# A mask added by four strip products, and index products moved ahead of the scores, in a sparse attention loop

## The chip, the core and the metric

The kernel runs on one core of a Trainium2 chip. The metric is the device time of one execution in microseconds (us). Work is done by five engines that run side by side and wait for one another through semaphores: TensorE (PE; its weight loads are listed as PEld), VectorE (DVE), ScalarE (ACT), GpSimd (POOL, here the issuer of gathers) and SyncE (SP, the issuer of most other DMAs). TensorE writes into PSUM, eight banks of 128 x 512 floats.

## The reference, cut to what matters

The program is a block of three layers on x of 2 x 1024 tokens of width 128: half a step of a small attention and mixture-of-experts layer, then sparse latent attention, then the first layer again. The change lies in the middle one:

```python
q_i = (x @ idx_wq).reshape(B_, L_, N_IDX_HEAD, D_HEAD)      # 4 index heads of 64
k_i = x @ idx_wk
s_i = jax.nn.relu(jnp.einsum('bthd,bsd->bths', q_i, k_i))
I = jnp.einsum('bths,h->bts', s_i, idx_w)
I = jnp.where(local[None], jnp.inf, I)                      # the last 64 positions always
I = jnp.where(causal[None], -jnp.inf, I)
_, idx = jax.lax.top_k(I, kk)                               # kk = 96
...
scores = (jnp.einsum('bhld,bhlkd->bhlk', q_c, k_c) + jnp.einsum('bhld,blkd->bhlk', q_r, key_r)) * scale
attn = jax.nn.softmax(scores.astype(jnp.float32), axis=-1).astype(v.dtype)
out = jnp.einsum('bhlk,bhlkd->bhld', attn, v)
```

Each token attends to its 64 local positions and to 32 that the index scores select.

## The kernel before, in words

Sparse attention works in 128 blocks of 16 tokens. The rows of a block are 128: four groups of 4 tokens x 8 heads. Scores of a block are a PSUM tile of 128 x 256: the left half is against 128 neighbouring keys, the right half against the selected keys. For the selected keys each group of 4 tokens has keys of its own (4 x 32 columns), so the right half is made by four products, each into 32 partitions of the tile, that is in 32 columns of TensorE's array (a strip). A table of masks in bf16 (maskb, five variants) is then added by one more product with the identity over the whole tile: outside the local window, and where the selected key belongs to another token of the group, a large number is added. The signs are turned, so a row's minimum takes the place of its maximum.

Blocks come in the order far, far, near, near. For a block of a far tile the selected key rows are gathered from memory by GpSimd, four gathers per block, two blocks at a time, hence bursts of eight; GpSimd waits until a block has been mixed before it fills that buffer again. Near blocks take their keys from a table on chip by products with one-hot matrices (L1121).

TensorE's order of one iteration i is written out by hand: `pe_turned(i)` turns the softmax weights of block i (L1149, for near blocks also L1152); `pe_keys(i + 3)` brings the keys of a later block (L1115 for far blocks, L1121 for near ones); `pe_scored(i + 2)` makes the scores (L1134 full array, L1137 strips, L1140 mask); then come index products of a later tile, if the table INDEX has any for i (L1102 for scores, L1096 to turn the list of selected indices); and `pe_mixed(i)` multiplies weights and values (L1165, L1168), in strips again. Before mixing TensorE waits for ScalarE's copy of the turned weights (L1388).

VectorE does, per iteration, the reciprocal of the row sums (L1836), the key product that rotates (L1822), the row minimum (L1831), the one-hot matrices (L1814), and steps of the top-32 selection (L1768, L1799 to L1803). ScalarE does the copy of the turned weights (L1388), the scaling (L1401), the exponential (L1395), and last the reading of index products (L1366, for the last head followed by a scaling pass, L1369). Index products use PSUM banks 0 and 1 in turn, so each waits (`ix_out`) until ScalarE has emptied the bank of the one before the last; for the last head that is after L1369. The list of indices is turned once VectorE has written it (`far_ready`).

Of the kernel before, what the change touches and what calls it, by code (L numbers as in the profile page):

```python
# [16 lines left out]
P = 128  # L17
# [15 lines left out]
STRIP = 32  # L33
# [14 lines left out]
NB = B * L // BT  # L48
GB = BT // 4
# [185 lines left out]
def build(nc, ins, const_ap, rot_ap, mask_ap, out):  # L235
# [10 lines left out]
    with ExitStack() as ctx:  # L246
# [3 lines left out]
        def sem(name):  # L250
            return ctx.enter_context(nc.semaphore(name))
# [11 lines left out]
        ident_b = sb("ident_b", [P, P], BF16)  # L263
# [35 lines left out]
        maskb = sb("maskb", [P, 5, 2 * P], BF16)  # L299
# [149 lines left out]
        gt_done, gts_ready, s_done, min_ready, pb_ready = (sem(n) for n in ("gt_done", "gts_ready", "s_done", "min_ready", "pb_ready"))  # L449
# [521 lines left out]
        def pe_sel(pe):  # L971
# [5 lines left out]
            for k in range(2):  # L977
                for j in range(NH // 2):
                    o = (k + 1) * NH * DH + j * P
                    m = pe.transpose(bank[5][:, (4 * k + j) * DC:(4 * k + j + 1) * DC], RAW[0:DC, o:o + P], ident[0:DC, 0:DC])  # L980
# [5 lines left out]
            for h in range(NH):  # L986
                r, j = slice((h % 2) * DH, (h % 2 + 1) * DH), h // 2
                m = pe.matmul(bank[4][h % 4 * DC:(h % 4 + 1) * DC, h // 4 * D:(h // 4 + 1) * D], UVT[r, j, :], WOUT[r, j, :],
                              start=True, stop=True)
# [5 lines left out]
            for n in range(8):  # L995
                pe.matmul(bank[n][:, :], WIQ[:, (n % 2) * P:(n % 2 + 1) * P], XT[:, (n // 2) * BANK:(n // 2 + 1) * BANK],
                          start=True, stop=True).then_inc(qi_done, 1)
# [4 lines left out]
            for q in range(4):  # L1002
                pe.wait_ge(qi_ready, 5 + q)
                for t in range(4):
                    m = pe.matmul(bank[4 + q][:, t * P:t * P + ROWKV], XT[:, (4 * q + t) * P:(4 * q + t + 1) * P], WKV[:, :],
                                  start=True, stop=True)
# [47 lines left out]
            for i in range(NB):  # L1054
                pe_turned(pe, i)
                if i + 3 < NB:
                    pe_keys(pe, i + 3)
                if i + 2 < NB:
                    pe_scored(pe, i + 2)
                for u in INDEX:  # L1060
                    if u[0] == i:
                        pe_index(pe, u)
                pe_mixed(pe, i)

            for gq in range(NG):
                if gq % (NG // B) == 0:
                    pe.wait_ge(oa_moved[gq // (NG // B)], 16 * NH * TB)
                for t in range(4):
                    tile = 4 * gq + t
                    for x in range(NH * DC // P):  # L1070
                        m = pe.matmul(bank[gq][:, t * P:(t + 1) * P], OAX[:, x, tile * P:(tile + 1) * P], MO[:, x, :],
                                      start=(x == 0), stop=(x == NH * DC // P - 1))
# [14 lines left out]
        def pe_index(pe, unit):  # L1087

            _, s, half, h = unit
            v = IX_AT[s, half, h]  # L1090
            if v >= 2:
                pe.wait_ge(ix_out, v - 1)
            o = bank[v % 2]
            if half is None:
                pe.wait_ge(far_ready, s // 2 + 1)
                pe.transpose(o[0:NSEL, 0:P], bidf[:, s // 2 % 2, :], ident).then_inc(ix_done, 1)  # L1096
                return
            tile = tile_of(s)
            b = tile // TB
            r = slice((h % 2) * DH, (h % 2 + 1) * DH)  # L1100
            lo, hi = half * BANK, min(scores_of(s), (half + 1) * BANK)
            pe.matmul(o[:, 0:hi - lo], QI[r, h // 2, tile * P:(tile + 1) * P], KI[r, b * L + lo:b * L + hi],  # L1102
                      start=True, stop=True).then_inc(ix_done, 1)
# [21 lines left out]
        def pe_scored(pe, x):  # L1125

            q, far, tile, k = place(x)
            if x >= 2:
                pe.wait_ge(pb_ready, x - 1)
            o = bank[2 + x % 2]  # L1130
            b, w0 = tile // TB, tile % TB * P + (LW if k >= 4 else 0)
            pe.wait_ge(qs_ready, x // 2 + 1)
            qs = QS[x // 2 % 2][:, x % 2 * P:(x % 2 + 1) * P]
            pe.matmul(o[:, 0:P], qs, KL[:, b, w0:w0 + P], start=True, stop=True)  # L1134
            pe.wait_ge(gts_ready, x + 1)
            for g in range(GB):
                pe.matmul(o[g * STRIP:(g + 1) * STRIP, P:2 * P], qs[:, g * STRIP:(g + 1) * STRIP],  # L1137
                          GTS[x % 3][:, g * P:(g + 1) * P], start=False, stop=True, skip_group_check=True)
            v = 4 if tile % TB == 0 and k < 4 else k % 4
            pe.matmul(o[:, 0:2 * P], ident_b[:, :], maskb[:, v, :], start=False, stop=True, skip_group_check=True).then_inc(s_done, 1)  # L1140

        def pe_turned(pe, x):

# [12 lines left out]
        def pe_mixed(pe, x):  # L1156

            q, far, tile, k = place(x)
            j, slot = x // 4, x % 4
            pe.wait_ge(pts_ready, x + 1)  # L1160
            if slot == 0 and j >= 4:
                pe.wait_ge(oa_ready, j - 3)
            o = bank[7][j % 4 * DC:(j % 4 + 1) * DC, slot * P:(slot + 1) * P]
            pts = PTS[x % 2]
            pe.matmul(o, KVS[:, tile, 2 * DR:ROWKV] if k >= 4 else KV64[:, tile, :], pts[:, 0:P], start=True, stop=True)  # L1165
            for g in range(GB):
                rows = G[(8 * q + k) % GR][:, g, 2 * DR:ROWKV] if far else pts[:, 2 * P + g * DC:2 * P + (g + 1) * DC]
                m = pe.matmul(o[:, g * STRIP:(g + 1) * STRIP], rows, pts[:, P + g * STRIP:P + (g + 1) * STRIP],  # L1168
                              start=False, stop=True, skip_group_check=True)
            m.then_inc(ob_done, 1)  # L1170
# [770 lines left out]
```

## Time and profile before

| | |
|---|---|
| median of 3 runs | 1865.69 us (1857.95 to 1869.09) |
| profiled execution | 1860.69 us, its span 1858.5 us |
| mean granted TensorE clock | 0.863 |
| TensorE busy | 1487.1 us, 80% of the span |
| VectorE busy | 1244.1 us, 67% |
| ScalarE busy | 995.5 us, 54% |
| GpSimd busy | 443.5 us, 24% |
| chain that ended last | PE 49%, DVE 12%, ACT 10%, another core or an unknown queue 6% |

The shares are means over stages with different limits; the first and last thirds of the span are the other two layers. Matmuls overlap, so their durations do not add up; the distance between their starts tells how fast they follow. "Remote" and "an unknown queue" are what the trace says of a wait whose semaphore update comes at a time that no engine's instruction ends. The number behind "<-" is the idle time of that engine just before the instruction.

### The profile page before, as it was taken

How to read it: one execution, taken by the hardware profiler on the slowest of the kernel's cores; microseconds unless marked ns; L12 is line 12 of the kernel's file. 1: busy time of each engine (PE TensorE's matmuls, PEld its weight loads, DVE VectorE, ACT ScalarE, POOL GpSimd, SP SyncE). 2: the span in 40 equal slices, each digit the busy share in tenths (PEclk: the TensorE clock that was granted, in tenths of full speed). 3: DMA queues.
4: the chain of work that ended last, by engine and by line, in shares of the span. 5: the costliest groups of instructions: out<-in, count | busy, mean ns of one | idle time of the engine just before them, and what ended most of it. 6: DMA issues, size and time to landing. Idle time of an engine off the chain costs nothing.

```text
span 1858.5 us, 32128 instructions
## 1 busy us (share of the span) xinstructions
PE 1487.1 (80%) x10708; PEld 948.7 (51%) x10708; DVE 1244.1 (67%) x2575; ACT 995.5 (54%) x1800; POOL 443.5 (24%) x751
## 2 busy tenths in 40 slices
PE   3699997899958365978878888888469999779995
PEld 2455554577744112555545455556335555457774
DVE  3678885677784657676666676644358788467777
ACT  2366665588846342434444445334226666468884
POOL 4122222000010500434444344441412232200000
PEclk8699998799977556988878889688769999879998
DMA  5211100112111233111121111120221111011110
GB/s 154 71 48 42 44 30 2 58 68 68 56 40 60 68 87 86 55 27 55 30 69 56 31 50 54 31 64 18 86 86 47 48 47 30 2 58 68 68 57 23
DMA packets 63686, 99.67 MB, mean 54 GB/s; under 512 B 20011, under 2 KB 43507, under 8 KB 61494
## 3 DMA queue, kind: packets, MB, share of 16 engines
q1 hardware_dynamic: 53910, 80.42, 13.9%
q0 software_dynamic: 8192, 16.79, 3.5%
q8 instruction: 73, 1.20, 0.3%
q10 hardware_dynamic: 1456, 0.80, 0.2%
q14 instruction: 55, 0.45, 0.1%
HBM read 73.39 MB, written 10.69 MB: 45 GB/s over the span
## 4 chain that ended last, share of the span: by engine, by line
PE 49%; DVE 12%; ACT 10%; issue 8%; another core or an unknown queue 6%; DMA 5%; DVEq 4%; SPq 2%; ACTq 1%; POOL 0%; POOLq 0%
PE twin L967 9%; PE twin L957 6%; PE twin L814 5%; PE twin L792 4%; PE twin L759 4%; PE twin L1121 4%; ACT arena L1188 3%; DMA ffn<-arena 3%; DVEq L1758 3%; ACT experts L1263 2%; PE twin L1149 1%; PE twin L766 1%; PE twin L1137 1%; PE twin L824 1%
## 5 line engine op out<-in xcount | busy, mean ns | idle before, releaser
L1188 ACT ACTIVATE arena<-twin 128x1024 f32<-128x1024 f32 x288 | 293.9, 1023 | 174.3 <-PE twin L792 172.2
L737 POOL DMA_INDIRECT arena<-kv_rows,IDX x256 | 247.9, 968 | 450.0 <-PE twin L1168 314.6
L1444 DVE TENSOR_REDUCE arena<-twin 128x8 f32<-128x1024 f32 (+1 forms) x160 | 195.3, 1225 | 76.8 <-PE twin L759 42.2
L1493 DVE TENSOR_TENSOR experts<-arena,experts 128x512 fp32r<-128x512 f32 x256 | 171.6, 690 | 71.0 <-ACT experts L1263 71.0
L1261 ACT ACTIVATE arena<-twin,bias 128x512 f32<-128x512 f32 x256 | 185.4, 724 | 46.1 <-PE twin L957 46.1
L957 PE MATMUL twin<-experts,experts 128*128 128x512 f32 x768 | 196.4, 402 | 7.6 <-ACT experts L1263 5.7
L759 PE MATMUL twin<-ffn,ffn 64*128 64x128 f32 (+3 forms) x1152 | 155.5, 352 | 49.5 <-DMA arena<-arena 27.4
L1434 DVE TENSOR_REDUCE arena<-twin 128x2 f32<-128x1024 f32 x128 | 153.1, 1222 | 51.4 <-PE twin L759 48.0
L1263 ACT ACTIVATE experts<-twin,bias 128x512 fp32r<-128x512 f32 x256 | 186.8, 730 | 0.0
L967 PE MATMUL twin<-experts,experts 128*128 128x512 f32 x768 | 182.3, 390 | 0.0
L1822 DVE TENSOR_TENSOR HN<-twin,RT 96x512 f32<-96x512 f32 x128 | 87.4, 683 | 139.1 <-remote 71.0
L700 POOL TENSOR_SCALAR_AFFINE_SELECT arena<-arena 128x256 f32<-128x256 f32 x256 | 99.6, 407 | 310.0 <-ACT arena L1188 310.0
L957 PEld LDWEIGHTS twin<-experts,experts 128*128 128x128 f32 x768 | 143.6, 192 | 54.7 <-ACT experts L1263 22.3
L792 PE MATMUL twin<-ffn,ffn 64*128 64x128 f32 (+3 forms) x960 | 149.3, 375 | 26.7 <-DMA ffn<-arena 22.0
L814 PE MATMUL twin<-arena 128*32 128x128 f32 (+3 forms) x1920 | 160.4, 435 | 2.6 <-POOL arena L700 1.6
L967 PEld LDWEIGHTS twin<-experts,experts 128*128 128x128 f32 x768 | 144.2, 188 | 30.6
L634 POOL TENSOR_TENSOR rstd<-vareps,neghalf 128x8 f32<-128x8 f32 x14 | 23.5, 1675 | 547.0 <-DVE vareps L1423 547.0
L759 PEld LDWEIGHTS twin<-ffn,ffn 64*128 64x128 f32 x1152 | 97.0, 202 | 83.5 <-ACT arena L1188 36.1
L1395 ACT ACTIVATE ATT<-twin,col 128x256 f32<-128x256 f32 x128 | 60.6, 473 | 144.7 <-DVE col L1831 128.4
L792 PEld LDWEIGHTS twin<-ffn,ffn 64*128 64x128 f32 x960 | 79.8, 190 | 108.8 <-issue 64.0
L1121 PE MATMUL twin<-XN,arena 128*128 128x512 bf16 x408 | 130.5, 469 | 1.6 <-issue 1.4
L1388 ACT ACTIVATE ATT<-twin 128x384 f32<-128x384 f32 (+1 forms) x128 | 55.6, 434 | 112.4 <-remote 103.2
(257 smaller groups left out, 2293.1 us busy)
## 6 DMA issues: line engine op xcount, KB each, us to landing
arena<-wt_rows SPq DMA_DIRECT2D x16, 1024.0 KB, 4.9
arena<-in_L_ffn_w SPq DMA_DIRECT2D x32, 256.0 KB, 5.2
ffn<-q_rows SPq DMA_DIRECT2D x64, 128.0 KB
ffn<-k_rows SPq DMA_DIRECT2D x64, 128.0 KB
XT<-idx_rows SPq DMA_DIRECT2D x16, 512.0 KB
q_rows<-ffn SPq DMA_DIRECT2D x8, 512.0 KB, 4.9
k_rows<-ffn SPq DMA_DIRECT2D x4, 1024.0 KB, 9.2
arena<-kv_rows,IDX POOLq DMA_INDIRECT x256
```

The source lines that it names most:

```text
L737: pool.indirect_dma_start(G[d % GR][:, g, :], None, kv_rows, bass.IndirectOffsetOnAxis(ap=IDX[:, q, k * GB + g:k * GB + g + 1], axis=0))\
L759: m = pe.matmul(bank[2 * slot + s][:, at * P:(at + blocks) * P], QB[buf][r, q * P:(q + 1) * P], KB[buf][r, k0 * P:(k0 + blocks) * P], star ...
L792: x = pe.matmul(bank[2 * slot + s][:, at * P:(at + 4 - p) * P], KB[buf][r, kc * P:(kc + 1) * P], QB[buf][r, (4 * g + p) * P:(4 * g + 4) * ...
L814: m = pe.matmul(bank[6][r:r + STRIP, p * P:], VS[buf][:, v:v + STRIP], PT[(UNITS * buf + u) % PT_RING][:, s, at * P:(at + 4 - p) * P], sta ...
L957: m = pe.matmul(bank[f][:, :], W1R[buf][w][:, f * P:(f + 1) * P], XR[x][:, tb * BANK:(tb + 1) * BANK], start=((w, x) == pairs[0]), stop=(( ...
L967: m = pe.matmul(bank[4 + k][:, :], W2R[buf][w][:, f, :], H1R[k][x][:, f, :], start=(f == 0 and (w, x) == pairs[0]), stop=(f == FC - 1 and ...
L1121: m = pe.matmul(o[:, :], TAB[part][:, 4 * b + c, :], OH[OH_AT[x][c] % OHR][:, :], start=(c == 0 and part == 0), stop=(c == n - 1 and part ...
L1188: act.activation(PT[(UNITS * buf + u) % PT_RING].rearrange("p s n -> p (s n)"), twin[2 * u % S_RING][:, :], ACT.Exp, scale=float(HD) ** -0 ...
L1261: act.activation(H1[tb % 2][:, f, :], bank[f][:, :], ACT.Gelu_apprx_tanh, bias=bias1[buf][:, f:f + 1])
L1263: act.activation(H1R[tb % 2][0][:, f, :], bank[f][:, :], ACT.Gelu_apprx_tanh, bias=bias1[buf][:, f:f + 1]).then_inc(gelu_done, 1)
L1444: dve.tensor_reduce(to, scores.rearrange("p (s t k) -> p s t k", s=2, t=to.shape[2]), AX_X, ALU.max).then_inc(max_done, 1)
L1493: dve.tensor_tensor(H1R[tb % 2][1][:, f, :], H1[tb % 2][:, f, :], H1R[tb % 2][0][:, f, :].bitcast(F32), ALU.subtract)\
```

## The change: mask products and order

The mask product over the full array becomes four products, each with 32 columns of the identity as weights and all 256 columns of the mask, into the four strips of 32 partitions; only the last one signals. And in an iteration that has index products, these are issued before the scores, not after.

```diff
@@ -1055,11 +1055,11 @@
                 pe_turned(pe, i)
                 if i + 3 < NB:
                     pe_keys(pe, i + 3)
-                if i + 2 < NB:
-                    pe_scored(pe, i + 2)
                 for u in INDEX:
                     if u[0] == i:
                         pe_index(pe, u)
+                if i + 2 < NB:
+                    pe_scored(pe, i + 2)
                 pe_mixed(pe, i)
@@ -1137,7 +1137,10 @@
             v = 4 if tile % TB == 0 and k < 4 else k % 4
-            pe.matmul(o[:, 0:2 * P], ident_b[:, :], maskb[:, v, :], start=False, stop=True, skip_group_check=True).then_inc(s_done, 1)
+            for g in range(GB):
+                m = pe.matmul(o[g * STRIP:(g + 1) * STRIP, 0:2 * P], ident_b[:, g * STRIP:(g + 1) * STRIP], maskb[:, v, :],
+                              start=False, stop=True, skip_group_check=True)
+            m.then_inc(s_done, 1)
```

TensorE's order in an iteration without index products, a near one (twin is PSUM, HN holds the rotated keys, ATT queries and weights, arena the gathered and other work buffers), before:

```order
L1134 MATMUL twin<-arena,ATT 128x128 [waits qs_ready,pb_ready]
L1137 MATMUL twin<-HN,ATT 32x128 [waits gts_ready]
L1137 MATMUL twin<-HN,ATT 32x128 x3
L1140 MATMUL twin<-maskb,ident_b 128x256
L1165 MATMUL twin<-ATT,arena 32x128 [waits pts_ready]
L1168 MATMUL twin<-ATT 32x32 x4
```

The same place in the change:

```order
L1134 MATMUL twin<-arena,ATT 128x128 [waits qs_ready,pb_ready]
L1137 MATMUL twin<-HN,ATT 32x128 [waits gts_ready]
L1137 MATMUL twin<-HN,ATT 32x128 x3
L1141 MATMUL twin<-maskb,ident_b 32x256 x4
L1168 MATMUL twin<-ATT,arena 32x128 [waits pts_ready]
L1171 MATMUL twin<-ATT 32x32 x4
```

One product over 128 output rows has become four over 32; nothing else moved (L1168 and L1171 of the change are L1165 and L1168 of before).

TensorE's order at two consecutive iterations of a far phase, from the last one-hot product of the first to the mixing of the second, before:

```order
L1121 MATMUL twin<-XN,arena 128x512 x2
L1134 MATMUL twin<-arena,ATT 128x128 [waits qs_ready,pb_ready]
L1137 MATMUL twin<-HN,ATT 32x128 [waits gts_ready]
L1137 MATMUL twin<-HN,ATT 32x128 x3
L1140 MATMUL twin<-maskb,ident_b 128x256
L1102 MATMUL twin<-arena 128x512 [waits ix_out] x2
L1165 MATMUL twin<-ATT,arena 32x128 [waits pts_ready]
L1168 MATMUL twin<-ATT,arena 32x32 x4
L1149 MATMUL twin<-const,ATT 128x128 [waits pts_ready,pn_ready]
L1149 MATMUL twin<-const,ATT 128x128
L1115 MATMUL twin<-const,arena 128x128 [waits gathered0,gts_ready]
L1115 MATMUL twin<-const,arena 128x128 x3
```

The same place in the change, to the index products of the second iteration:

```order
L1121 MATMUL twin<-XN,arena 128x512 x2
L1102 MATMUL twin<-arena 128x512 [waits ix_out] x2
L1134 MATMUL twin<-arena,ATT 128x128 [waits qs_ready,pb_ready]
L1137 MATMUL twin<-HN,ATT 32x128 [waits gts_ready]
L1137 MATMUL twin<-HN,ATT 32x128 x3
L1141 MATMUL twin<-maskb,ident_b 32x256 x4
L1168 MATMUL twin<-ATT,arena 32x128 [waits pts_ready]
L1171 MATMUL twin<-ATT,arena 32x32 x4
L1152 MATMUL twin<-const,ATT 128x128 [waits pts_ready,pn_ready]
L1115 MATMUL twin<-const,arena 128x128 [waits gathered0,gts_ready]
L1115 MATMUL twin<-const,arena 128x128 x3
L1102 MATMUL twin<-arena 128x320 [waits ix_out] x2
```

The index products, which wait for ScalarE (`ix_out`), now stand between the keys and the scores, in both iterations, and the mixing follows the mask directly.

## Rows read from the trace of the kernel before

**Rows 1.** Busy time by stretch (PE, PEld, DVE, ACT, POOL, clock, DMA share, GB/s).
```profile
729.00:1297.00 568.00, 474.57 (x4010) 295.93 (x4009) 348.91 (x910) 247.54 (x697) 222.44 (x232) 0.85 0.16 44
...
1262.00:1297.00 35.00, 33.25 (x339) 22.85 (x339) 18.08 (x48) 18.25 (x53) 0.00 (x0) 0.89 0.02 5
```
**Rows 2.** Waits from 729 to 1297 us: us in total, times, longest.
```profile
POOL arena L737 <- PE twin L1168: 314.6, 29, 91.2
...
ACT ATT L1388 <- remote: 103.2, 43, 5.1
DVE HN L1822 <- remote: 71.0, 32, 4.9
...
DVE col L1831 <- remote: 35.9, 16, 4.3
...
PEld twin L1140 <- issue: 29.5, 128, 0.4
```
**Rows 3.** Timeline of GpSimd: start, us, line, operation [idle before <- releaser].
```profile
775.67 0.94 POOL L737 DMA_INDIRECT arena<-kv_rows,IDX  x1 [9.14 <-PE twin L1168]
...
813.89 0.94 POOL L737 DMA_INDIRECT arena<-kv_rows,IDX  x1 [11.00 <-PE twin L1168]
...
832.45 0.94 POOL L737 DMA_INDIRECT arena<-kv_rows,IDX  x1 [8.87 <-PE twin L1168]
```
**Rows 4.** Timelines of TensorE, ScalarE and VectorE in two gather bursts.
```profile
814.94 0.28 PE L1140 MATMUL twin<-maskb,ident_b 128*128 128x256 bf16 x1
...
816.75 0.41 DVE L1831 TENSOR_REDUCE col<-twin 128x1 f32<-128x256 f32 x1
...
818.61 0.28 PE L1140 MATMUL twin<-maskb,ident_b 128*128 128x256 bf16 x1
...
820.99 0.49 ACT L1388 ACTIVATE ATT<-twin 128x384 f32<-128x384 f32 x1 [2.08 <-remote]
...
823.83 0.69 DVE L1822 TENSOR_TENSOR HN<-twin,RT 96x512 f32<-96x512 f32 x1 [4.87 <-remote]
825.33 0.42 DVE L1831 TENSOR_REDUCE col<-twin 128x1 f32<-128x256 f32 x1 [0.81 <-remote]
...
843.88 0.42 DVE L1831 TENSOR_REDUCE col<-twin 128x1 f32<-128x256 f32 x1 [2.92 <-remote]
```
**Rows 5.** Timeline of TensorE at the end of the loop.
```profile
1278.12 0.44 PE L1149 MATMUL twin<-const,ATT 128*128 128x128 f32 x2
1278.40 0.81 PE L1121 MATMUL twin<-XN,arena 128*128 128x512 bf16 x3
...
1279.36 0.43 PE L1137 MATMUL twin<-HN,ATT 128*32 128x128 f32 x8
1279.72 0.28 PE L1140 MATMUL twin<-maskb,ident_b 128*128 128x256 bf16 x1
1279.93 0.41 PE L1165 MATMUL twin<-ATT,arena 128*32 128x128 f32 x2
...
1280.52 0.44 PE L1149 MATMUL twin<-const,ATT 128*128 128x128 f32 x2
```
**Rows 6.** Groups by line, 729 to 1297 us: xcount | busy us, mean ns | idle before.
```profile
L1102 PE MATMUL twin<-arena 64*128 64x512 f32 (+4 forms) x152 | 35.6, 529 | 0.1
```
**Rows 7.** Timeline of TensorE in a far phase with index products.
```profile
773.68 1.13 PE L1102 MATMUL twin<-arena 64*128 64x512 f32 x4
774.74 0.41 PE L1165 MATMUL twin<-ATT,arena 128*32 128x128 f32 x2
...
776.04 0.39 PE L1134 MATMUL twin<-arena,ATT 128*128 128x128 f32 x2
...
776.93 0.82 PE L1102 MATMUL twin<-arena 64*128 64x320 f32 x4
```
**Rows 8.** Timeline of ScalarE in the same far phase.
```profile
774.85 1.26 ACT L1366 ACTIVATE arena<-twin,aw 128x512 f32<-128x512 f32 x2
776.18 0.72 ACT L1369 ACTIVATE arena<-arena,sg 128x512 f32<-128x512 f32 x1
```

## The prediction

> **What bounds the kernel now.** The first view is the busy time by stretch. The change touches only the loop over 128 blocks of sparse attention, from 729 to 1297 us, which is 568 of the 1858.5 us of the span. There TensorE is busy 474.57 us at a mean granted clock of 0.85 [rows 1]. Nothing outside these 568 us should move, and 1% of the whole time, 18.7 us, is 0.15 us for each of the 128 iterations.
>
> The second view is the table of waits. GpSimd waited 29 times for the last product of a mixing step, 314.6 us in all [rows 2]; each of these waits ends with a burst of gathers. The other large waits bear the name "remote": ScalarE 103.2 us before it copies the turned weights, VectorE 71.0 us before the key product and 35.9 us before the row minimum [rows 2].
>
> The third view shows such bursts. GpSimd issues eight gathers, the first at 813.89 us; the next burst begins at 832.45 [rows 3]. Inside it TensorE starts a mask at 818.61. It had turned a block's weights before that, yet ScalarE, which reads them, starts only at 820.99, and VectorE reads the scores under that mask only at 825.33 [rows 4]. The reader is to see that other engines get TensorE's results several microseconds late while gathers run. The lateness ends 825.33 - 813.89 = 11.44 us after the first gather, and in the next burst 843.88 - 832.45 = 11.43 us after it [rows 3, 4]. I take this as a window that the gathers set and that TensorE's order of work does not. 29 windows of 11.4 us are 331 us of the 568; a faster TensorE gains nothing in them.
>
> The fourth view is the end of the loop, where no gathers are left. From 1262 to 1297 us TensorE is busy 33.25 of 35 us [rows 1] and goes from step to step without a gap; an iteration takes 1280.52 - 1278.12 = 2.40 us [rows 5]. Here TensorE is the bound, and I take it to be so in the one iteration before each burst too.
>
> **The mask in strips.** In [rows 5] the eight passes of the score strips start at 1279.36, the mask at 1279.72, mixing at 1279.93: 0.57 us from strips to mixing. The passes are together busy 0.43 us and one lasts about 0.28 (as the mask, whose 0.28 stands there), so the last starts 0.15 us after the first, and the mask 0.21 us after that. The weight side stands idle before each of the 128 masks, 29.5 us in all, 0.23 us each [rows 2]. The mask is a product over the full array between products in 32-column strips, and mixing is in strips again.
> Four mask strips need no change of form. They may follow the score strips as one pass of those follows the other, 0.13 us at most of the 0.15. Their 256 columns of bf16 are half of 512, which follow each other at (0.81 - 0.38)/2 = 0.215 us in the one-hot product [rows 5], so mixing may follow 0.108 us later. New length: 0.15 + 0.13 + 0.108 = 0.39 us against 0.57. I take 0.18 us saved. Bounds: 0.21 us saved if the whole gap ahead of the mask goes; and a loss if the four do not run side by side: 4 x 0.108 = 0.43 in place of 0.108, so 0.71 us, 0.14 us more than now. I take the saving, since the nearest row, the score strips in the same four places, starts eight passes within 0.15 us.
> The Trainium skill ("TensorEngine Tiling (Array Packing)", Instruction Overhead) states about 60 cycles of overhead for each matmul; three products more would by that be an estimated 0.075 us per iteration off the saving. The eight strip passes do not bear that out: 0.15 us over seven steps is 0.02 us each, under 60 cycles even at 2.4 GHz.
>
> **The index products ahead of the scores.** 152 records of the index line, four to a pair of products [rows 6], are 38 iterations with two index products; 7 iterations turn indices instead; 83 have neither. In such a pair's iteration the array changed form ahead of the strips, the mask, the index and the mixing; now it does so ahead of the index, the full scores and the strips. Three changes remain of four, so I take half the saving, 0.09 us.
> The move has a price elsewhere. In the far phase of [rows 7] the index products start at 773.68, right behind the mask, and mixing at 774.74: they take 1.06 us, and now they lie ahead of the scores. VectorE's row minimum, ScalarE's exponential behind it and ScalarE's emptying of the index banks behind that, from 774.85 [rows 8], all come about 1.0 us later. And a new wait appears. The next iteration's index products need the two banks that ScalarE empties, the second only after an extra scaling pass, which ends at 776.18 + 0.72 = 776.90 [rows 8]. Before, they started at 776.93 [rows 7], just after. Now that pass ends near 777.95, while TensorE, whose scores began at 776.04, would be at the index products near 776.25. So it stands some 1.7 us, with the scores, the mask and mixing queued behind, and with the 0.8 us of the index products themselves [rows 7] those scores come 2.5 us late. But the gather window that began at 775.67 [rows 3] hides most of it.
> There are six such far phases in the loop, of four iterations each (24 of the 38; the other 14 are seven pairs of the near tiles). I put the part that outlives the window at 0.7 us each, between 0 (all hidden) and 2.5 + 1.0 us. The near pairs I put at nothing: at 816.75 the row minimum ran 1.8 us after its mask began at 814.94 [rows 4], since VectorE was still selecting, and that slack covers their shorter index products; where the cover goes a pair costs up to 1 us, 7 us in all. The turning of indices waits for VectorE's list and now has the scores behind it; but the reader of those scores is VectorE itself, which does the list first, so nothing; without that cover, the 0.4 us that the mask's step lasts, seven times.
> The moved products issue no DMA and pass no queue of SP or GpSimd. 768 more TensorE instructions (3 products, a weight load and a product each, 128 times) stand against 8019 in the loop [rows 1]; no wait in [rows 2] is for code, so nothing.
>
> **The sum.** At the end of the loop 35 / 2.4 = 14 iterations x 0.18 = 2.5 us. Bursts follow every fourth mixing; of the 29 iterations before them 13 hold index products. So 16 x 0.18 = 2.9 us and 13 x 0.09 = 1.2 us. Against it 6 x 0.7 = 4.2 us. Net 2.4 us less. The profiled execution took 1860.69 us (span 1858.5), so 1858.3; the median of the three runs, 1865.69, is 5.0 us above that execution, so the forecast for a median is 1863 us. The three runs differ by 0.6%; a change within 1% counts as none.
>
> **Rivals.**
> *The saving counts everywhere.* If the window is not fixed but each result waits its turn, every iteration gains: 83 x 0.18 + 45 x 0.09 = 19 us, and a result that gets out ahead of each window could double it: 1828 to 1847 us. For it: inside the window results come out one by one, at 820.99, 823.83 and 825.33 [rows 4]. Against it: two windows of one length to 0.01 us. Chance 0.21.
> *The index products block the scores, and it is slower.* This is the wait for ScalarE's banks, paid in full: 6 x 3.5 = 21 us, and the near pairs 7 us, less the 6.6 us gained: 1887 us. It decides from the point where ScalarE's scaling pass ends after TensorE has finished the next keys, and where the window ends later when TensorE is late. For it: the margin of 0.03 us between 776.90 and 776.93 [rows 7, 8]. Against it: the window. Chance 0.14.
> *The strips do not run side by side*, so the change does not do what it says. The 43 TensorE-bound iterations lose 0.14 us in place of the gain: 6 us, plus 4.2 us: 1876 us. Chance 0.05.
> The forecast, a small gain and a small loss that nearly cancel, has 0.60; its own range is 1852 to 1873 us.
>
> **How the numbers follow.** The range 1842 to 1884 takes in the forecast's, the third rival, and the nearer parts of the first two. Faster by over 1%: the first rival, 0.21. Slower by over 1%: the second, 0.14. The rest, 0.65, is no change.
>
> **What would show it.** Right: the weight side's idle time before the mask falls from 29.5 us to a few; 0.39 us from strips to mixing; windows that still end 11.4 us after the first gather; in far phases index products that wait a microsecond or more for ScalarE, with late scores behind them. Wrong: windows whose length moves with TensorE's order, mask strips 0.1 us apart, or a loop longer or shorter than 568 us by more than 12 us.

## The result and the profile after

The changed kernel takes 1872.67 us (median of 16 runs, 1862.29 to 1883.77) where the kernel before, on the same chip, takes 1859.82 (16 runs): a ratio of 1.0057, 95% interval 1.0034 to 1.008. By the ratio that is some 10 us slower, by the medians 12.9; the forecast was 2.4 us faster. The time lies in the range and within 1%, but it moved the other way.

The profiled execution has a span of 1875.2 us (1858.5 before). The first view is the busy time by stretch, with the columns of [rows 1]; the stretch is the loop, from its first mask to its last:

```profile
733.23:1309.70 576.47, 468.82 (x4347) 309.05 (x4336) 348.73 (x906) 242.30 (x692) 225.76 (x232) 0.83 0.16 44
```

The same stretch of the kernel before:

```profile
730.22:1291.88 561.66, 469.39 (x3959) 291.97 (x3956) 347.38 (x906) 245.48 (x692) 222.44 (x232) 0.85 0.16 45
```

The loop is 576.5 us long; before, it was 561.7. TensorE's busy time in it is nearly the same, 468.82 and 469.39 us, at a granted clock of 0.83 in the place of 0.85; what grew is its idle time, by some 15 us.

The second view is one line's instructions, with idle time of its engine ahead of them and who waited for them. The mask (L1140 before, L1141 now):

```profile
L1141 PE MATMUL twin<-maskb,ident_b x512: 269/273/421, 733.2 to 1309.4; 128*32 128x256 bf16 x171
...
  issue: 1.8, 4
...
  DVE col L1834: 45.7, 36
```

The weight side's 29.5 us ahead of the masks [rows 2] are 1.8. VectorE's row minimum (L1834) now waits 45.7 us for the mask; it had been 7.2. The index products (L1102) of the loop, with the idle time ahead of them:

```profile
L1102 PE MATMUL twin<-arena x152: 272/536/1220, 739.9 to 1206.8; 64*128 64x512 f32 x48, 64*128 64x320 f32 x32, 64*128 64x192 f32 x24, 64*128 64x448 f32 x24
...
  ACT arena L1369: 28.7, 38
  issue: 23.2, 22
  ACT arena L1372: 8.3, 10
```

This adds up TensorE and its weight side, which often wait at the same time. The two stood 37.0 us for ScalarE's reading of the index banks (L1369) and the scaling pass behind it (L1372), 14.2 us of it ahead of the products themselves, and 23.2 us more for no releaser that the profile names (6.9 us ahead of the products). Before, the same 152 instructions waited 0.3 us for ScalarE, and the group's idle time is 0.1 us on TensorE itself [rows 6].

The third view is the timelines of one far phase, the one of [rows 7, 8]. TensorE, ScalarE, VectorE, GpSimd:

```profile
774.76 0.42 PE L1137 MATMUL twin<-HN,ATT 128*32 128x128 f32 x8
775.00 0.29 PE L1141 MATMUL twin<-maskb,ident_b 128*32 128x256 bf16 x4
775.12 0.38 PE L1168 MATMUL twin<-ATT,arena 128*32 128x128 f32 x2
...
776.99 0.80 PE L1102 MATMUL twin<-arena 64*128 64x320 f32 x2 [0.43 <-ACT arena L1369]
778.36 0.80 PE L1102 MATMUL twin<-arena 64*128 64x320 f32 x2 [0.56 <-ACT arena L1372]
779.09 0.49 PE L1134 MATMUL twin<-arena,ATT 128*128 128x128 f32 x2
...
785.16 1.85 PE L1102 MATMUL twin<-arena 64*128 64x320 f32 x4 [3.34 <-issue]
...
790.49 4.53 PE L1121 MATMUL twin<-XN,arena 128*128 128x512 bf16 x12
...
796.37 2.75 PE L1121 MATMUL twin<-XN,arena 128*128 128x512 bf16 x12
...
777.58 0.72 ACT L1372 ACTIVATE arena<-arena,sg 128x512 f32<-128x512 f32 x1
...
784.58 0.94 ACT L1369 ACTIVATE arena<-twin,aw 128x320 f32<-128x320 f32 x2 [1.91 <-issue]
...
781.65 0.42 DVE L1834 TENSOR_REDUCE col<-twin 128x1 f32<-128x256 f32 x1 [3.67 <-remote]
...
783.73 0.75 DVE L1771 SCALAR_TENSOR_TENSOR arena<-arena,sgp 128x512 f32<-128x512 f32 x1 [0.16 <-issue]
...
776.03 0.94 POOL L737 DMA_INDIRECT arena<-kv_rows,IDX  x1 [5.87 <-PE twin L1171]
...
800.55 0.94 POOL L737 DMA_INDIRECT arena<-kv_rows,IDX  x1 [13.88 <-PE twin L1171]
```

From strips to mixing it is 775.12 - 774.76 = 0.36 us, and from the first mask strip to mixing 775.12 - 775.00 = 0.12. Then the index products wait 0.43 and 0.56 us, and the scores (L1134) come at 779.09, into the gathers that began at 776.03; the row minimum, 0.42 us of work, has waited 3.67 us. The next index products wait 3.34 us. The profile names no releaser for that, but ScalarE's reading (L1369) began only at 784.58, right behind VectorE's addition of 783.73. The one-hot products after them (L1121) take 4.53 us for twelve products which at 796.37 take 2.75. From this burst to the next are 24.5 us; before, 17.6 (775.67 to 793.23). Over all six far phases the stretch that holds the index products became 27 us longer, 4.5 each on average: 5.2 to 7.0 in four of them, and 0.3 and 2.0 in the two whose second half of index products is 192 and 64 columns wide. All other stretches of the loop together became shorter.

### The profile page after: what moved, and what is told of

It reads as the page before. It is cut to its first block, busy times and chain, and to the rows that moved or that the text cites. A ratio compares the mean times of both kernels' runs of the same rounds, so it can differ in the third digit from the quotient of the medians.

```text
span 1875.2 us, 32896 instructions
## 1 busy us (share of the span) xinstructions
PE 1486.8 (79%) x11092; PEld 967.6 (52%) x11092; DVE 1245.4 (66%) x2575; ACT 992.6 (53%) x1800; POOL 446.9 (24%) x751
## 4 chain that ended last, share of the span: by engine, by line
PE 53%; DVE 12%; ACT 10%; issue 8%; DMA 5%; DVEq 4%; another core or an unknown queue 4%; SPq 2%; ACTq 1%; POOL 0%; POOLq 0%
PE twin L967 9%; PE twin L957 6%; PE twin L814 5%; PE twin L1121 5%; PE twin L792 4%; PE twin L759 4%; ACT arena L1191 4%; DVEq L1761 3%; DMA ffn<-arena 3%; PE twin L1102 2%; ACT experts L1266 2%; PE twin L1152 1%; PE twin L1137 1%; PE twin L766 1%
## 5 line engine op out<-in xcount | busy, mean ns | idle before, releaser
L759 PE MATMUL twin<-ffn,ffn 64*128 64x128 f32 (+3 forms) x1152 | 155.3, 352 | 49.8 <-DMA arena<-arena 26.8
L1121 PE MATMUL twin<-XN,arena 128*128 128x512 bf16 x408 | 129.5, 466 | 0.9 <-issue 0.6
L1834 DVE TENSOR_REDUCE col<-twin 128x1 f32<-128x256 f32 x128 | 53.9, 421 | 91.9 <-PE twin L1141 45.7
```

The lines of the kernel that those rows point to most:

```text
L759: m = pe.matmul(bank[2 * slot + s][:, at * P:(at + blocks) * P], QB[buf][r, q * P:(q + 1) * P], KB[buf][r, k0 * P:(k0 + blocks) * P], star ...
L1121: m = pe.matmul(o[:, :], TAB[part][:, 4 * b + c, :], OH[OH_AT[x][c] % OHR][:, :], start=(c == 0 and part == 0), stop=(c == n - 1 and part ...
```

## The experiments

The theory was that the far phases cost all of the loss and the strips gain (theory 1). The rivals were that the strips cost (theory 2), or that the move costs wherever index products are (theory 3). The runs came in five groups; the kernel before took 1858.67, 1864.87, 1863.39, 1861.94 and 1862.10 us (medians) in them. A difference between medians of two groups holds that difference too, up to 6.2 us.

### Each half of the change alone

**Strips alone** (1858.67 beside it):

```
  pe_scored: mask by four strip products, as in the change
- for u in INDEX: pe_index(pe, u)       # ahead of the scores
  if i + 2 < NB: pe_scored(pe, i + 2)
+ for u in INDEX: pe_index(pe, u)       # behind them, as before
```

> The mask goes by four products in the column strips as in the change, and the index products stay behind the scores as in the kernel before. Theory 1 (the strips gain, and the whole loss of the change lies in the far phases, where the index products now stand ahead of the scores): without the move the far phases are as before, so 8 to 12 us faster than the kernel before, about 1848 to 1852 where that takes 1860. Theory 2 (four instructions in the place of one cost TensorE time in every iteration, and the move does little): as slow as the change, 1866 or more. In the trace the weight load ahead of the mask should wait about 2 us in all by theory 1, in the place of 29.5, and the far phases take within 1 us of those of the kernel before.

Measured: 1843.14, ratio 0.9919 (0.9892 to 0.9946), 15.5 us faster, more than theory 1 expected.

**The move alone**: `pe.matmul(o[:, 0:2 * P], ident_b[:, :], maskb[:, v, :], ...)` in the place of the four strips.

> The mask is one full product as in the kernel before, and the index products go ahead of the scores as in the change. Theory 1: the far phases pay all of the loss (27 us in the change's trace) and nothing is gained by strips, though the move itself spares a change of mode in the iterations with index products (1 us): 1880 to 1888, slower than the change. Theory 2 (the strips cost): near the kernel before, 1856 to 1862.

Measured: 1881.57, ratio 1.0134 (1.01 to 1.0167), 22.9 us slower. The loss is the move's and the strips pay back part of it; theory 2 falls.

**Far products behind the scores, near ones ahead**:

```
-                    if u[0] == i:
+                    if u[0] == i and u[1] % 2 == 1:
                         pe_index(pe, u)
                 if i + 2 < NB:
                     pe_scored(pe, i + 2)
+                for u in INDEX:
+                    if u[0] == i and u[1] % 2 == 0:
+                        pe_index(pe, u)
```

> The change, but the index products and the turning of the indices that fall into far phases (even steps of the list) go behind the scores again; those of the near phases stay ahead of them. Theory 1 (the loss is in the far phases alone): 8 to 12 us faster than the kernel before, within 2 us of the strips alone. Theory 3 (the move costs about the same wherever index products are issued, near phases too): half of the loss stays, 1857 to 1862 where the kernel before takes 1860, and 5 us or more slower than the strips alone.

Measured: 1843.85, ratio 0.9924 (0.9896 to 0.9953): the strips alone, to 0.7 us. Near pairs cost nothing ahead of the scores; theory 3 falls.

**Index products behind the mixing**: the two lines of `pe_index` stand below `pe_mixed(pe, i)`.

> The mask goes by strips; the index products go behind the mixing, at the end of an iteration, so that neither the scores nor the mixing can wait behind them. Theory 1 (what an index product costs is what it puts off behind itself): as the strips alone or up to 3 us better, since the mixing no longer waits for it. Rival: at that place an index product that waits for its bank puts off the turning of the next iteration, on which ScalarE and the mixing hang, and the far phases pay again: 5 us or more over the strips alone.

Measured: 1845.88, ratio 0.9926 (0.9899 to 0.9952), as the strips alone. It gains nothing further, and the rival's loss does not come.

### Is the price made by the gathers?

Two things stood open: why a far phase costs 4 us and more where 0.7 was forecast, and why the strips gain 15.5 us where 6.6 was reckoned.

**The kernel before without gathers, and the change without gathers** (the first six blocks are still gathered; the other 58 are left out, and their products work on old rows):

```
                     if d >= GR:
-                        pool.wait_ge(ob_done, position(d - GR) + 1)
+                        continue
...
-                pe.wait_ge(gathered[d % GR], 16 * GB * (d // GR + 1))
+                pe.wait_ge(gathered[d % GR], 16 * GB)
```

> The kernel before with the gathers of its first six blocks alone; the other 58 blocks are left out, and the far blocks work on the old rows. It is the base for the next run. If the gathers hold TensorE's signals back, the loop loses most of its 210 us of waits for late signals; the four iterations at the end of the loop that have no gathers beside them take 10 us in the place of 18, but have no index work: 1640 to 1760.

> The changed kernel with the same gathers left out. Theory 1 (the bank wait of about 1 us is dear only because it pushes the scores into a window in which signals come late): without windows the change is worth its reckoned parts, between 12 us faster and 6 us slower than the kernel before without gathers. Rival (the wait for ScalarE's banks and the shorter time for the mixing cost by themselves): 10 us or more slower than that kernel, as with gathers.

Measured: 1740.87 and 1754.56; the change is 13.7 us slower without gathers too. That is the rival's outcome. **Strips alone, without gathers**:

> The strips alone, with the gathers left out as in the kernel before without gathers (1741). From the trace of that kernel and of the change without gathers, the iterations that have no index products became 0.24 us shorter each: 10 to 16 us faster than 1741, 1725 to 1731, and the move then costs 24 to 30 us of the change's 1755. Rival (strips gain in the last iterations alone): 1736 to 1741, and the move costs 14 to 19.

Measured: 1719.13, faster than either outcome had it. So without gathers the strips gain 21.7 us and the move costs 35.4; reckoned by the ratios, which take out the difference between the two groups, 18.8 and 32.8. With gathers these are 15.5 and 26. The window of the gathers, which I took after the result for the cause, is not the cause. As the cover that the prediction took it for, it hides little of the price. By the traces the six far phases, five iterations each from mixing to mixing, take 28.6 us more in the change than with strips alone when there are no gathers, 3.7 to 6.6 each, and 24.1 with gathers. The whole loop takes 30.4 and 26.8 us more. What a phase pays is seen by four consecutive iterations of the same work, each from one mixing's signal to the next (columns of [rows 1]), in one of the two dearest phases. Strips alone, without gathers:

```profile
764.35:767.29 2.94, 2.94 (x35) 2.13 (x36) 2.41 (x8) 2.54 (x7) 0.00 (x0) 1.00 0.02 6
767.29:771.02 3.73, 3.72 (x38) 2.52 (x38) 2.94 (x7) 1.98 (x5) 0.00 (x0) 1.00 0.28 77
771.02:775.89 4.87, 4.50 (x42) 2.95 (x44) 2.77 (x9) 2.90 (x8) 0.00 (x0) 1.00 0.42 162
775.89:780.00 4.11, 4.11 (x39) 2.60 (x40) 2.84 (x6) 1.65 (x5) 0.00 (x0) 1.00 0.02 4
```

The change without gathers:

```profile
764.07:769.41 5.34, 4.34 (x35) 2.79 (x36) 2.88 (x9) 3.47 (x8) 0.00 (x0) 0.87 0.01 3
769.41:776.15 6.74, 6.44 (x39) 4.32 (x40) 4.57 (x12) 2.70 (x8) 0.00 (x0) 0.50 0.23 80
776.15:781.65 5.50, 5.50 (x43) 3.27 (x44) 1.84 (x6) 2.38 (x7) 0.00 (x0) 0.81 0.26 97
781.65:785.76 4.11, 4.11 (x39) 2.60 (x40) 2.84 (x6) 1.66 (x5) 0.00 (x0) 1.00 0.02 4
```

Four iterations take 21.69 us in the place of 15.65. The first loses 2.40 us: two bank waits, and the products between them. The second loses 3.01 us: TensorE, which stood idle for 1.00 us in the first, has a granted clock of 0.50, that is 1.2 GHz, in the place of 2.4. The third has 0.81 and loses 0.63. The waits, in TensorE's timeline of that kernel:

```profile
765.29 0.80 PE L1102 MATMUL twin<-arena 64*128 64x320 f32 x2 [0.43 <-ACT arena L1369]
766.66 0.80 PE L1102 MATMUL twin<-arena 64*128 64x320 f32 x2 [0.57 <-ACT arena L1372]
```

and the same four instructions in the kernel before without gathers:

```profile
764.46 0.82 PE L1102 MATMUL twin<-arena 64*128 64x320 f32 x4
```

Four in one go take 0.82 us; two and two, parted by a wait, 0.80 us each. The two products of an iteration use different halves of the array's rows. The Trainium skill ("TensorEngine Tiling (Array Packing)", Key Properties) says that different tiles work in parallel. These rows agree: the second wait takes away that overlap as well as its own 0.57 us.

### Which wait, or the length?

**ScalarE reads the index banks ahead of the exponential**, but for the first two products of a far tile's second half:

```
+                for u in INDEX:
+                    if u[0] == i and not late(u):    # late: u[2] == 1 and u[3] < 2
+                        act_index(act, u)
                 if i + 2 < NB:
                     act_weights(act, i + 2)
                 for u in INDEX:
-                    if u[0] == i:
+                    if u[0] == i and late(u):
                         act_index(act, u)
```

> The change, and ScalarE reads an iteration's index products before that iteration's exponential instead of behind it (but for the first two of a far tile's second half, which wait for VectorE's additions of the same iteration), so that their banks are free before the next iteration asks for them. Theory 1a (the far phases pay because the index products wait for ScalarE's reading, by which the scores fall into the gathers' window): most of the 27 us is given back, 1845 to 1857. Rival 1b (the products' own length ahead of the scores does it, 1.2 us at full clock and 2.5 at half): 1865 or more, as the change; reading ahead of the exponential may also put off the exponential by the 0.8 us of two readings and make it slower.

Measured: 1849.97, ratio 0.9927 (0.99 to 0.9955), faster than the kernel before. Most of the price is given back, perhaps all, since the strips alone have 0.9919. Without gathers:

> The change with ScalarE's reading of the index products ahead of the exponential, gathers left out. Theory W (the price of a far phase is the wait for the bank and the half clock behind it): within 8 us of the strips without gathers. Theory L (the price is the products' 0.6 to 1.8 us between the keys and the scores): half of the price or more stays, 1740 to 1750.

Measured: 1736.31, 17.2 us over the strips, between the ranges of the two theories: half of the price is gone and half stays. With gathers little of that half shows, so there the bursts do cover it. **Short products**: the far tiles' index products are cut to 64 columns, without gathers, and ScalarE still reads the whole width (`if s >= 4 and s % 2 == 0: hi = lo + TILE`).

> The change with the gathers left out and the far tiles' index products cut to their first 64 columns from the third tile on (the other scores keep what was in the bank), while ScalarE reads whole banks as before. Theory W: the wait stays, and with it most of the price, 1745 to 1753. Theory L: most of the price goes, 1728 to 1738.

Measured: 1749.29, 5.3 us under the full length, though from another group. TensorE's own work on the products is a small part, and the wait theory stands, but it had a hole. TensorE and ScalarE in the run that reads ahead without gathers, second far iteration:

```profile
774.05 1.85 PE L1106 MATMUL twin<-arena 64*128 64x320 f32 x4 [1.59 <-ACT arena L1376]
...
773.47 0.95 ACT L1376 ACTIVATE arena<-twin,aw 128x320 f32<-128x320 f32 x2 [1.72 <-DVE arena L1778]
```

ScalarE's own reading (L1376 here) waits 1.72 us for VectorE's additions (L1778), which must free one of the four buffers it writes to. VectorE adds only behind the row minimum of the same iteration, so late scores put off the additions, these the reading, and this the next index products. ScalarE waits as long with strips alone:

```profile
768.62 0.95 ACT L1369 ACTIVATE arena<-twin,aw 128x320 f32<-128x320 f32 x2 [1.67 <-DVE arena L1771]
```

There the index products stand behind the scores, start at 769.21 and lose nothing by it. The wait is not new; the move puts the scores behind it. **A ring of six buffers and every reading ahead**, without gathers (to make room, the gathers of four blocks are kept in the place of six):

```
-        RL = [RLS[:, i, :] for i in range(4)]
+        RL = [RLS[:, i, :] for i in range(6)]
...
-            if r >= 4:
-                act.wait_ge(sc_used, r - 3)
+            if r >= 6:
+                act.wait_ge(sc_used, r - 5)
```

> The change without gathers, with ScalarE's reading of every index product ahead of the exponential, and a ring of six buffers in the place of four between ScalarE's reading and VectorE's additions; for their space the gathers of the first four blocks are kept in the place of six. Theory W2 (the price of the move, 35 us over the strips' 1719, is a chain of two waits: the bank waits for ScalarE's reading, which stands behind the exponential, 18 us by the run that read ahead; and that reading waits for VectorE's additions to free a buffer, the other 17): both waits gone, within 6 us of the strips without gathers, 1714 to 1725. Rival (the products' length ahead of the scores and the clock are the rest): 1730 or more.

Measured: 1731.86, 12.7 us over the strips. That is outside the 1714 to 1725 of the two waits alone, and 2 us above the rival's bound: the rival's outcome. The same four iterations in its trace:

```profile
763.06:766.00 2.94, 2.94 (x35) 2.17 (x36) 2.50 (x8) 2.79 (x7) 0.00 (x0) 1.00 0.03 6
766.00:769.40 3.40, 3.39 (x38) 2.34 (x38) 2.71 (x7) 1.36 (x4) 0.00 (x0) 1.00 0.03 5
769.40:777.21 7.81, 5.95 (x42) 3.40 (x44) 4.08 (x12) 3.13 (x8) 0.00 (x0) 0.78 0.37 135
777.21:781.32 4.11, 4.11 (x39) 2.60 (x40) 2.84 (x6) 1.65 (x5) 0.00 (x0) 1.00 0.01 4
```

The first two iterations are no longer than with strips alone, 2.94 and 3.40 against 2.94 and 3.73, with the products ahead of the scores: neither wait is left there. The third now takes 7.81 us, because the turning waits for weights that ScalarE scaled late. ScalarE was not busy with its readings then; it stood idle for VectorE's reciprocal (L1839). TensorE, ScalarE and VectorE in that trace:

```profile
770.93 0.44 PE L1152 MATMUL twin<-const,ATT 128*128 128x128 f32 x2 [1.54 <-ACT ATT L1404]
...
770.37 0.51 ACT L1404 ACTIVATE ATT<-ATT,inverse 128x256 f32<-128x256 f32 x1 [2.82 <-DVE inverse L1839]
...
765.57 0.42 DVE L1834 TENSOR_REDUCE col<-twin 128x1 f32<-128x256 f32 x1 [0.30 <-PE twin L1141]
```

and the turning and the row minimum in the strips alone without gathers:

```profile
771.24 0.44 PE L1152 MATMUL twin<-const,ATT 128*128 128x128 f32 x2 [0.22 <-ACT ATT L1404]
...
765.87 0.42 DVE L1834 TENSOR_REDUCE col<-twin 128x1 f32<-128x256 f32 x1
```

From the row minimum to the turning it is 5.36 and 5.37 us: VectorE does the one-hot matrices, the additions and the reciprocal in between. But the row minimum starts 2.51 us after the first iteration's start (763.06) in the place of 1.52 (764.35), since the index products now stand ahead of its scores. So VectorE is 1 us late, and TensorE pays for it in the third iteration, at a granted clock of 0.78.

So removing the two waits gives back 22.7 of the 35.4 us. Of the other 12.7, the traces put 8.2 into the far phases, 2.7 into this one, the dearest. In this phase it is what the rival named: the products' length ahead of the scores, which TensorE pays by way of VectorE, and the clock. Where the rest lies is not shown.

### The breaks in the bursts

**A break**: the second four gathers of a burst wait for one mixing more, in the kernel before.

```
-                        pool.wait_ge(ob_done, position(d - GR) + 1)
+                        pool.wait_ge(ob_done, position(d - GR) + 1 + d % 2)
```

> The kernel before, but the second block of a burst of gathers (gathers 5 to 8) waits for one mixing more than now, so that every burst has a break in its middle. Theory B (what GpSimd's gathers hold back is TensorE's signals, and a break lets them through; the strips gained 15 us where 6.6 were reckoned because 27 of their 29 bursts had a break, against 16 of 27 in the kernel before): faster, by 5 to 15 us, 1845 to 1855 where the kernel before takes 1860, with nothing of TensorE's work changed. Rival (the break is a by-product of another order, and costs its 1.2 us and more per burst): the same or slower, 1860 to 1880.

Measured: 1799.06, ratio 0.9652 (0.9615 to 0.9689): 65.8 us faster with TensorE's work untouched, where 5 to 15 were expected. GpSimd's timeline in that kernel, and then the waits of other engines for late signals (us in total, times, longest):

```profile
771.83 1.09 POOL L737 DMA_INDIRECT arena<-kv_rows,IDX  x1 [0.30 <-issue]
775.28 0.94 POOL L737 DMA_INDIRECT arena<-kv_rows,IDX  x1 [2.35 <-PE twin L1168]
```

```profile
ACT ATT L1388 <- remote: 45.5, 27, 3.2
...
DVE HN L1822 <- remote: 26.2, 18, 2.6
...
DVE col L1831 <- remote: 3.5, 2, 1.8
```

The break at 775.28 lasts 2.35 us. The waits on "remote" are 75.2 us; they were 210.1 [rows 2]. **Strips with the break** (1863.39 beside it):

> The strips alone, and the wait for one mixing more in the middle of a burst of gathers (the break alone took 1799 where the kernel before took 1865). Theory B (of the 15 us that the strips gained, about half came from breaks that opened by themselves, and half from the shorter way from scores to mixing): where every burst has its break anyway, the strips add the shorter way alone, 5 to 10 us: 1789 to 1794. Rival (the strips' 15 us have nothing to do with breaks): 15 us or more over the break alone, 1784 or less. If the way of the scores is no longer what ends an iteration: 0 to 3 us, 1796 to 1799.

Measured: 1795.59, ratio 0.9636 (0.9593 to 0.9678), 3.5 us under the break alone, within what the two intervals leave open. **The change with the break**, and **with the break and reading ahead**:

> The whole change with the break in every burst. Theory 1c (a far phase pays for the wait for ScalarE's bank, for the index products' length ahead of the scores and for the half clock that follows the wait, whatever the gathers do: 24 us in all without gathers): 20 to 28 us over the strips with the break, about 1812 to 1818. Rival 1a (it pays because the scores fall into the long window): with windows half as long the price falls to half or less, 1800 to 1805.

> The change with the break in every burst and ScalarE's reading of the index products ahead of the exponential. Theory 1c: most of the price of the far phases goes with the wait for the banks: 0 to 8 us over the strips with the break, 1790 to 1800. Rival (reading ahead helped by chance of the order against the gathers): 10 us or more over them.

Measured: 1830.40 (0.981, 0.9766 to 0.9854) and 1810.15 (0.971, 0.967 to 0.9751), that is 34.8 and 14.6 us over the strips with the break. The price of the move is about that without gathers, 35.4, and 17.2 when reading ahead; rival 1a falls a second time. Both missed the numbers expected, since the second wait was not yet known. The second lies where its rival put it, 10 us or more over the strips; but as much is left without gathers, so the order against the gathers does not make it.

**Gathers in twos**, with strips, and then without them (diff against the strips):

```
-                    if d >= GR:
-                        pool.wait_ge(ob_done, position(d - GR) + 1)
                     for g in range(GB):
+                        if d >= GR and g % 2 == 0:
+                            pool.wait_ge(ob_done, position(d - GR) + 1 + d % 2 + g // 2)
```

> The strips, and gathers in twos: each pair of gathers waits for one mixing more than the pair before, so that an iteration has two gathers where it now has eight in one of four. Theory B (signals pass when GpSimd has no gather under way, so a signal is late by the rest of a pair, 2.5 us at most, in the place of 11): faster still than with one break, 1770 to 1790. Rival (each iteration now has a late signal on the way from scores to mixing, where with one break half of the iterations had none): slower than with one break, 1795 to 1820.

Measured: 1754.25, ratio 0.9411 (0.937 to 0.9451), 109 us faster than the kernel before and 118 than the change: the best version, and better than theory B's 1770 to 1790. Waits for late signals in it:

```profile
DVE col L1834 <- remote: 10.4, 9, 1.6
...
ACT ATT L1391 <- remote: 4.3, 4, 1.7
...
DVE HN L1825 <- remote: 3.1, 2, 1.7
```

17.8 us are left. Without strips:

> The kernel before, with gathers in twos, each pair waiting for one mixing more (with strips: 1754). If the strips' gain is 0.18 to 0.24 us in each iteration whenever late signals do not cover it, 10 to 20 us slower than with strips, 1764 to 1774. Rival (as with one break, where the strips added 3 us): 1754 to 1760.

Measured: 1763.84, ratio 0.9479 (0.9454 to 0.9504): the strips are worth 9.6 us here, 12.7 by the ratios.

## Why the prediction was wrong

**The mask's step was right.** It is 0.36 us from strips to mixing where 0.39 was forecast and 0.57 stood before; the weight side's idle time fell from 29.5 to 1.8 us. The Trainium skill ("TensorEngine Tiling (Array Packing)", Key Properties) says that a change of tiling mode drains the engine; the trace agrees, with those 29.5 us ahead of a full product between strips. The rival in which strips do not run side by side is out: it put 0.43 us between the first mask strip and the mixing, and 0.12 were measured.

**Where the mask's saving counts was mis-sized.** The prediction let it count in 43 of 128 iterations, 6.6 us. The strips alone gave 15.5 us with gathers, 21.7 without, 9.6 with pairs and 3.5 with one break. 21.7 / 128 = 0.17 us (0.15 with the 18.8 of the ratios): without gathers it counts nearly everywhere, which is the first rival's mechanism and, at 1843 us, within its range. The premise that failed is that a window is of one length and TensorE's order of work has no part in it. It was read from two bursts, and both are of the 14 without a break. The other 15 of the 29 have one, in which late signals come out; that of [rows 7] has one 6 us after its first gather:

```profile
781.63 0.94 POOL L737 DMA_INDIRECT arena<-kv_rows,IDX  x1 [1.12 <-remote]
```

GpSimd and VectorE in one burst of the strips alone:

```profile
786.87 0.94 POOL L737 DMA_INDIRECT arena<-kv_rows,IDX  x1 [6.77 <-PE twin L1171]
...
792.84 0.94 POOL L737 DMA_INDIRECT arena<-kv_rows,IDX  x1 [1.20 <-remote]
...
794.60 0.41 DVE L1834 TENSOR_REDUCE col<-twin 128x1 f32<-128x256 f32 x1
```

The row minimum behind the key product, whose scores before came out 11.4 us after the first gather (804.60, of the burst at 793.23), runs 7.7 us after it, behind a break of 1.20 us in which GpSimd itself waited. The breaks that open by themselves are more in that kernel (27 of 29 bursts, against 15 of 29 before; the expectation had miscounted these as 16 of 27), but its waits on "remote" for the three lines sum to 205.7 us, hardly under 210.1. How much of the 15.5 us are breaks is not settled.

**The far phases' price was the step that failed.** It was put at 0.7 us each, 4.2 in all, with 3.5 each as the bound. Measured: the change against the strips alone differs by 1.0057 - 0.9919 = 1.4% or 26 us, 4.3 for each phase. The first wait was seen where it is, and its size was right: the index products wait 0.43 and 0.56 us, since a reader that comes late held the bank, as the margin of 0.03 us said [rows 7, 8]. The scores behind them start 779.09 - 776.03 = 3.06 us after the first gather where it was 776.04 - 775.67 = 0.37, so 2.7 us later, and 2.5 was forecast. Three things were missed. "The gather window hides most" was wrong: by the traces a phase costs 4.8 us more than with strips alone without gathers and 4.0 with them, so the window hides less than a quarter. The bound had no term for the clock: the iteration at a granted clock of 0.50 lost 3.01 us, more than the 2.40 of the one with the waits ahead of it. And the reader of the banks has a wait of its own, for VectorE's additions behind the late row minimum, at which the second iteration's products wait again. That is 3.34 us in the change's trace and 1.59 when reading ahead without gathers; in the change without gathers, where TensorE came to it late at half clock, 0.30. So "slower, because index products block the scores", which had a chance of 0.14, is the mechanism that happened; its 1887 us were too high, since near pairs cost nothing and the strips gained more.

**The near pairs at nothing were right**, as far as the intervals of some 5 us tell: with them ahead of the scores 1843.85, behind 1843.14. The turning of indices at nothing was not tried by itself.

**The sum**: forecast 6.6 gained and 4.2 lost; measured about 15.5 gained and 26 lost. Two terms of opposite sign were both too small, one more than twofold and one sixfold; that the time stayed in the range is luck. Two of the prediction's own signs of being wrong came: windows whose length moves with TensorE's order, and a loop 14.8 us longer where 12 was the limit.

## What to carry to other kernels

Ahead of moving a product forward, follow the buffer that it writes to its reader, and that reader's own waits to their ends: here TensorE waits for ScalarE, and ScalarE for VectorE, which works on what TensorE is late with. A wait of 1 us on TensorE should be priced with the clock of the stretch behind it, here another 3 us. A group of waits that the profile gives to "remote" is worth a break in the other engine's burst before any instruction is made shorter: GpSimd's waits, moved, gave 65.8 us with one break and 98 with twos, where the mask gave 3.5 to 21.7.

## What the hardware showed that was not expected

In these traces TensorE's signals reach other engines late while GpSimd issues gathers one behind the other, and a pause in the burst (1.20 and 2.35 us in the rows shown) lets them out. Waits for them on the three lines were 210.1 us with eight gathers in a row, 75.2 with four and four, 32.2 with twos (14.7, 9.2 and 8.3 us), 17.8 with twos and strips, and none in the traces without gathers. The first four make the same gathers, so the waits go with how these are spread and not with how many there are. The times are 1864.87, 1799.06, 1763.84 and 1754.25 us; without gathers it is 1740.87, and 1719.13 with strips. Where the signals are held is not shown by any run here.
